# DLRM tower: two groups of row transposes moved forward, lookup 3 between the Gram halves, weights loaded ahead of the second id load

## What was changed

In the first step, groups 2 and 3 of tile 1 are transposed and copied too (`f > 0` instead of `0 < f <= TG + 2`), and in every later step the groups 2 and 3 of tile 1 of the same pair stand at the step's end instead of in the next step. Lookup 3 moves in between the two halves of tile 1's Gram products, the first two groups of tile 0 move ahead, and the two halves of layer 2 are separated by a lookup. ScalarE's copies follow. The load of the ids of tile 1 of pair 1 is issued behind w1, b1 and b2.

```diff
--- before.py
+++ after.py
@@ -222,13 +222,12 @@
             load_next_ids(0, 0)
             for f in range(8, NOH):
                 load_table(f)
-
-            load_next_ids(0, 1)
             sp.dma_start(w1s[:, 0:KC - 1, :], w1[0:(KC - 1) * P, :].rearrange("(c p) n -> p c n", p=P)).then_inc(s_w1, 16)
             for a, b in ((0, LAST_WIDE), (LAST_WIDE, LAST)):
                 sp.dma_start(w1s[a:b, KC - 1, :], w1[(KC - 1) * P + a:(KC - 1) * P + b, :]).then_inc(s_w1, 16)
             sp.dma_start(b1s[:, :], b1).then_inc(s_w1, 16)
             sp.dma_start(b2s[:, :], b2).then_inc(s_w2, 16)
+            load_next_ids(0, 1)
             sp.dma_start(w2s[:, :, :], w2.rearrange("(c p) n -> p c n", p=P)).then_inc(s_w2, 16)
             sp.dma_start(w3s[:, :], w3).then_inc(s_w2, 16)
             with sp.Fori(1, NPAIR - 1) as p:
@@ -408,7 +407,7 @@
                         round_table(1)
                     if f + 2 < NOH:
                         round_table(f + 2)
-                    if 0 < f <= TG + 2:
+                    if f > 0:
                         copy_transposed(0, (f - 1) // TG, (f - 1) % TG)
                     if f == SHARE[SHARE_OF[f]][-1]:
                         copy_lookups(0, SHARE_OF[f])
@@ -419,14 +418,13 @@
 
             def step(p, last):
                 load_next_ids(p, 1)
-                for g in (2, 3, 4):
-                    copy_transposed(p - 1, 1, g)
+                copy_transposed(p - 1, 1, 4)
+                copy_transposed(p, 0, 0)
                 copy_lookups(p, 0)
-                copy_transposed(p, 0, 0)
                 copy_inputs(p - 1, 0)
                 load_dense(p, 0)
+                copy_transposed(p, 0, 1)
                 copy_lookups(p, 1)
-                copy_transposed(p, 0, 1)
                 copy_inputs(p - 1, 1)
                 load_dense(p, 1)
                 copy_transposed(p, 0, 2)
@@ -439,11 +437,13 @@
                 copy_layer(p - 1, 1)
                 copy_transposed(p, 1, 0)
                 copy_lookups(p, 3)
-                copy_layer(p - 1, 2)
                 copy_transposed(p, 1, 1)
                 copy_lookups(p, 4)
+                copy_layer(p - 1, 2)
+                copy_transposed(p, 1, 2)
+                copy_lookups(p, 5)
                 copy_layer(p - 1, 3)
-                copy_lookups(p, 5)
+                copy_transposed(p, 1, 3)
 
             def copy_tile_layer1(c, s):
                 src = xb[c // 2][:, c % 2 * P:c % 2 * P + P] if s == 0 else lb[c]
@@ -459,8 +459,7 @@
                 step(p, False)
             q = NPAIR - 1
             step(q, True)
-            for g in (2, 3, 4):
-                copy_transposed(q, 1, g)
+            copy_transposed(q, 1, 4)
             copy_inputs(q, 0)
             for u in range(2):
                 act.wait_ge(s_l, u + 1)
@@ -577,26 +576,25 @@
                 with pe.If(more):
                     lookup(p, 0)
                 gram_products(p - 1, 0, 0)
-                transpose_rows(p - 1, 1, 2)
+                transpose_rows(p - 1, 1, 4)
                 with pe.If(more):
                     lookup(p, 1)
                 gram_products(p - 1, 0, 1)
-                transpose_rows(p - 1, 1, 3)
-                transpose_rows(p - 1, 1, 4)
                 with pe.If(more):
+                    transpose_rows(p, 0, 0)
                     lookup(p, 2)
                 gram_products(p - 1, 1, 0)
+                with pe.If(more):
+                    lookup(p, 3)
                 gram_products(p - 1, 1, 1)
                 with pe.If(more):
                     step_rest(p)
 
             def step_rest(p):
-                transpose_rows(p, 0, 0)
-                lookup(p, 3)
                 transpose_rows(p, 0, 1)
                 transpose_inputs(p - 1, 0)
+                transpose_rows(p, 0, 2)
                 lookup(p, 4)
-                transpose_rows(p, 0, 2)
                 transpose_inputs(p - 1, 1)
                 lookup(p, 5)
                 transpose_rows(p, 0, 3)
@@ -607,11 +605,13 @@
                 transpose_rows(p, 1, 0)
                 lookup(p, 7)
                 layer2(p - 1, 0)
-                layer2(p - 1, 1)
                 transpose_rows(p, 1, 1)
                 lookup(p, 8)
+                layer2(p - 1, 1)
+                transpose_rows(p, 1, 2)
+                lookup(p, 9)
                 layer3(p - 1)
-                lookup(p, 9)
+                transpose_rows(p, 1, 3)
 
             def tile_layer1(s):
                 pe.wait_ge(s_hf, NPAIR * 2 - 1 + s)
```

## What the kernel has to compute

```python
e = jnp.stack([tbl_f[ids[:, f]] for f in range(27)], axis=1)     # (2048, 27, 128)
interactions = jnp.einsum('bnd,bmd->bnm', e, e)
i, j = jnp.triu_indices(27, k=1)
z = interactions[:, i, j]                                        # (2048, 351)
h = jnp.concatenate([z, dense_ctx], axis=1)                      # (2048, 367)
h = jnp.maximum(h @ W_top1 + b_top1, 0.0)                        # (367, 512)
h = jnp.maximum(h @ W_top2 + b_top2, 0.0)                        # (512, 256)
y = h @ W_top3                                                   # (256, 1)
```

## The kernel as it stood

| what | value |
|---|---|
| time, median of 3 runs (lowest to highest) | 384.32 us (382.85 to 385.24) |
| time of the profiled execution, and its span | 384.32 us, 382.1 us |
| TensorE busy, whole span | 352.5 us (92%) |
| VectorE, ScalarE busy | 260.2 us (68%), 166.1 us (43%) |
| GpSimd busy, 272 gathers, 3.6 to 346 us | 260.7 us (68%) |
| TensorE busy in 40 to 50 us | 8.24 of 10 us |
| TensorE busy in 184 to 340 us | 153.71 of 156 us |
| TensorE busy in 350 to 382 us | 25.51 of 32 us |
| chain that ended last, share by engine | PE 83%, DMA 7%, DVE 5%, issue 2%, ACT 1% |
| TensorE waits for gathered rows | 8.4 us, 6 times |

### One profiled run, no edit

The page is one execution under the profiler, slowest core; times in us unless marked ns, Lnnn a source line. Parts: engine busy times, 40 slices in busy tenths (PEclk is TensorE's granted clock), DMA queues, the critical chain, the costliest instruction groups (busy, mean ns, idle before and its releaser), DMA issues.

```text
span 382.1 us, 15099 instructions
## 1 busy us (share of the span) xinstructions
PE 352.5 (92%) x6337; PEld 326.6 (85%) x6337; DVE 260.2 (68%) x771; ACT 166.1 (43%) x215; POOL 260.7 (68%) x280
## 2 busy tenths in 40 slices
PE   5676897899999999999999999999999999999876
PEld 5566786799989999899989999899989999899766
DVE  2789995597667857696767856795767756793121
ACT  2347711374325451473326541473327542464432
POOL 5777877777777777777777777777777777771000
PEclk9889868999999999999999999999999999999999
DMA  6999763224232323223232323223232325220000
GB/s 160 220 216 205 155 187 91 53 64 87 52 87 54 88 56 83 56 63 78 59 86 50 89 54 85 57 62 78 59 80 57 88 50 89 52 52 21 0 0 3
DMA packets 27048, 30.81 MB, mean 81 GB/s; under 512 B 10181, under 2 KB 21061, under 8 KB 27034
## 3 DMA queue, kind: packets, MB, share of 16 engines
q0 software_dynamic: 8704, 17.84, 18.0%
q1 hardware_dynamic: 6698, 8.01, 9.4%
q10 hardware_dynamic: 11632, 4.76, 6.5%
HBM read 30.55 MB, written 0.05 MB: 80 GB/s over the span
## 4 chain that ended last, share of the span: by engine, by line
PE 83%; DMA 7%; DVE 5%; issue 2%; ACT 1%; SPq 0%
PE xb L501 40%; PE gb L524 14%; PE mb L545 10%; PE tb L509 8%; PE mb L554 6%; DVE onehot L289 3%; DMA idb<-ids_u 2%; DMA raw<-tbl 2%; DMA ids_u<-ids 2%; DVE tab L272 2%; PE mb L536 1%; PE xb L622 1%; PE mb L564 1%; DMA ids<-ids_t 1%; PE mb L648 1%
## 5 line engine op out<-in xcount | busy, mean ns | idle before, releaser
L251 POOL DMA_INDIRECT rows<-tbl,idx x272 | 259.9, 955 | 84.5 <-issue 79.2
L289 DVE TENSOR_SCALAR onehot<-idb,rown 125x256 fp32r<-125x256 uint16 x688 | 212.9, 382 | 69.9 <-PE xb L501 67.1
L501 PE MATMUL xb<-onehot,tab 125*128 125x256 f32 x1408 | 194.5, 294 | 5.5 <-DVE onehot L289 5.5
L501 PEld LDWEIGHTS xb<-onehot,tab 125*128 125x128 f32 x1408 | 180.5, 198 | 7.8 <-issue 4.7
L362 ACT ACTIVATE emb<-tb 128x384 f32<-128x384 f32 (+1 forms) x80 | 85.1, 1088 | 52.5 <-PE tb L509 52.5
L354 ACT ACTIVATE emb<-xb 128x512 f32<-128x512 f32 (+1 forms) x48 | 50.1, 1044 | 72.0 <-PE xb L501 37.2
L524 PE MATMUL gb<-emb 128*32 128x27 f32 x4096 | 55.0, 195 | 9.1 <-issue 3.2
L524 PEld LDWEIGHTS gb<-emb 128*32 128x32 f32 x4096 | 45.5, 108 | 19.4 <-issue 13.6
L509 PE MATMUL tb<-ident,rows 128*128 128x128 f32 x272 | 44.2, 284 | 8.9 <-DMA rows<-tbl,idx 8.4
L509 PEld LDWEIGHTS tb<-ident,rows 128*128 128x128 f32 x272 | 32.0, 144 | 13.8 <-DMA rows<-tbl,idx 9.6
L545 PE MATMUL mb<-h,w1s 128*128 128x256 f32 x168 | 38.7, 379 | 0.0
(11 more groups left out here) (46 smaller groups left out, 69.1 us busy)
## 6 DMA issues: line engine op xcount, KB each, us to landing
idb<-ids_u ACTq DMA_DIRECT2D x14, 320.0 KB
rows<-tbl,idx POOLq DMA_INDIRECT x272
raw<-tbl SPq DMA_DIRECT2D x4, 448.0 KB
raw<-tbl SPq DMA_DIRECT2D x3, 560.0 KB
h<-tbl SPq DMA_DIRECT2D x2, 448.0 KB
h<-tbl SPq DMA_DIRECT2D x1, 560.0 KB
w1s<-w SPq DMA_DIRECT2D x1, 512.0 KB, 3.5
w2s<-w SPq DMA_DIRECT2D x1, 512.0 KB
```

Source lines behind the costliest of these rows:

```text
L251: pool.indirect_dma_start(out=rows[s][:, j, :], out_offset=None, in_=tables[f][:, :], in_offset=bass.IndirectOffsetOnAxis(ap=idx[s][:, f:f ...
L289: ins = dve.tensor_scalar(onehot[slot][:, i, :], these, rown[:, tcol[KT[f]] + t:tcol[KT[f]] + t + 1], None, ALU.is_equal)
L501: ins = pe.matmul(dst, tab[f][:, part, t, :], onehot[slot][:, i, :], start=(t == 0 and part == 0), stop=(t == KT[f] - 1 and part == PARTS ...
```

## A guess before measuring

The prediction took TensorE to bound the steps and a chain of dependent work the last pair's tail. It summed 384.3 us, less 1.6 for the tail, plus 2.1 for the steps, to 384.8 us, range 382.0 to 387.6.

## On the chip

New time over old: 1.0109, so slower.

| what | before | changed |
|---|---|---|
| median of 20 runs (lowest to highest) | 385.05 us (381.18 to 387.63) | 388.67 us (386.51 to 390.74) |
| ratio to before, 95% interval | | 1.0109 [1.0085, 1.0133], or about 4.2 us |
| time and span of the profiled execution | 384.32 us, 382.1 us | 390.47 us, 388.2 us |
| mean step, layer 3 to layer 3, six steps | 42.64 us | 43.76 us |
| end of the last pair's lookup 9 to the end of the span | 23.95 us | 23.34 us |

What follows compares the result with a forecast made beforehand.

Steps and rivals of the forecast that it cites:

- The new wait: In each step, lookup 4 waits for ScalarE's copy of the first lookups, so TensorE stands about 0.5 us.
- The splitting of the Gram products: In each step, splitting the second tile's 256 Gram matmuls into two runs of 128 saves 0.2 us.
- net loss 0.3 us a step, 2.1 us in all: In the seven steps, the wait of lookup 4 less the saving from split Gram products.
- The tail: After the last lookups, fewer transpose copies gain 1.0 us, and work moved into a wait 0.6: 1.6 us.
- The weights' load and the gathers: Earlier weight load counted as nothing: DMA has room there, and gathers lead TensorE by over 10 us.

Runs made afterwards that it cites:

- the best variant: The changed kernel with lookup 3 put back behind both Gram halves and the step's end in about its old shape: 383.44 us, ratio 0.9953.

## Review

### Why the prediction was wrong in its size

The prediction had said 384.8 us, 0.5 us above a base of 384.3 and within 1%, with a range up to 387.6. The kernel took 388.67 us, 1.09% more than before. That it would be slower, and that the steps lose what the tail wins, was forecast; the loss of the steps was several times too small: 1.12 us a step instead of 0.3.

**Main cause.** In every pair's step, lookup 3 now stands between the two halves of the second tile's Gram products, so that the next lookup, 4, must wait for ScalarE's copy; that is 0.6 of the 1.12 us a step. With lookup 3 alone put back the kernel took 383.85 us, no slower than before (ratio 1.0006), and the mean step fell from 43.76 to 43.15 us. The same move made in the kernel before costs 0.7% by itself, and in the best variant, whose steps are as short as before, 1.25%.

Below, a block's time runs from its first record to that of the next block, as a mean of six steps, so that the times of a step add up.

**The new wait: right, a little small.** The prediction had lookup 4 stand 0.5 us for ScalarE's copy of the first lookups, which can start only when the second tile's products are done. TensorE sat idle for 0.37 us a step (2.6 us in seven steps), but the transpose group ahead of lookup 4 takes 0.85 us, and 0.25 with lookup 3 put back: the wait costs 0.60 us a step. The idle time alone says too little, as it leaves out that matmuls in an unbroken stream overlap. The prediction counted nothing between the end of the copy (296.49) and the start of lookup 4 (296.63); these 0.14 us are about what it lacked. With the copy cut to half its lookups the step fell by only 0.22 us; that does not make the wait smaller, as the half copy often started 0.3 us later and lookup 4 was still held up by 0.33 us.

**The splitting of the Gram products: the credit came and was spent.** The prediction credited 0.2 us a step for two runs of 128 instead of one of 256. The second tile's products went from 3.98 to 3.80 us, 0.18 less. But lookup 3, with Gram products behind it, takes 2.10 instead of 2.00 us.

**The step that failed** is "net loss 0.3 us a step, 2.1 us in all": it measured 1.12 us a step, because it set terms at nothing. The largest is the new end of the step. Before, lookup 9 ran straight into the next pair's lookup 0, 36 matmuls in one run; now layer 3 and a transpose group of the next tile stand between, and lookup 0 starts anew. From lookup 7 to the next Gram products this costs 0.30 us (14.62 against 14.32 with the old end). With this end put back as well as lookup 3, the mean step was 42.65 us against 43.15, and the ratio to before 0.9953 against 1.0006; the other 0.2 us of that lie in Gram products, whose gaps vary, and may not be the end's doing. The second term is the first tile's Gram products, which went from 3.60 to 3.82 us; the same products took 3.74 with lookup 3 put back, 3.76 with the step's end put back and 3.65 with both, and the cause stays open. Together: 0.60 for the wait, 0.30 for the end, 0.22 for the first tile's products and 0.10 for lookup 3, less 0.18 for the second tile's products, and 0.08 in smaller blocks, make 1.12.

The Trainium skill, page "TensorE: Matmul & The Clock Gate", section "Step-by-step: what each phase is for", says that the engine pulls weight loads ahead of matmuls under way, so that the next tile's weights load while this one computes. This case's trace agrees for a stream that runs on (a lookup matmul each 0.12 us, with weight loads of 0.20 us each hidden). That the lost overlap of weight loads is what makes the wait cost 0.24 us more than its idle time was not tested here.

**The tail: held, but for one term.** The prediction gave 1.0 us for one transpose copy instead of three behind the last lookups, with VectorE's turn of the Gram buffer as the new last wait, and 0.6 us for a transpose group and layer 3 that pass in front of that wait, 1.6 us in all. The turn did become the releaser, and the way from the end of lookup 9 to the second tile's products shrank from 6.07 to 5.17 us, with the group and layer 3 now inside it. But those products, in two halves in the tail as well, then took 3.01 instead of 2.71 us, and 0.3 us of the gain went; with lookup 3 put back they took 2.71 again. With lookup 3 and the step's end put back, so that the shift of the two groups stands alone, the kernel is 0.47% faster than before (0.17 to 0.77%), or 1.8 us (0.9 us by the medians).

**The weights' load and the gathers: the outcome held as far as can be told, its reason did not.** The prediction counted nothing for issuing the weights' load early, as DMA had room there and the gathers led TensorE by over 10 us. The load was issued at 36 us instead of 50, in a stretch where the DMA engines of the kernel before had a busy share of 0.97 (30 to 40 us), and it took 8.9 instead of 3.5 us to land. Nor did the gathers lead there: the kernel before already waited 1.8 us for gathered rows at 37 us. Still, with the old order put back the kernel took 388.87 us (ratio 1.0079, against 1.0109, not told apart), and it showed a wait of 6.2 us for gathered rows. That wait varies between executions: two kernels with the same first step and the same early load showed 7.2 and 2.6 us.

**What stays open.** The spans of the two profiled executions differ by 6.1 us: 6.7 in the six steps, less 0.6 from the end of the last lookup on. The medians differ by 3.6 us, and the ratio gives 4.2 us (3.3 to 5.1). The profiled execution of the changed kernel was 1.8 us above its median and that of the kernel before 0.7 below, which makes the 2.5 us between 6.1 and 3.6. So the loss in the steps is shown, but the time saved elsewhere in a typical execution is not seen in these two profiles. Where executions differ is seen in one comparison: the kernel with the weights' load put back has the same steps (43.82 us), its profiled span was 3.3 us longer than the changed kernel's, and 2.9 of these had passed by the end of pair 1's last lookup (105.23 against 102.30 us). One profile for each kernel cannot settle more. What can differ there is seen too: behind the wait of 7.2 us for gathered rows the granted clock was 0.66 of full in 40 to 50 us, between the levels of 1.2 and 2.4 GHz, and the lookup behind it took 4.27 us; in the kernel with lookup 3 put back, whose waits there were 2.0 and 0.7 us, the granted clock was 0.94 and such a lookup took 2.63.

### What to carry to other kernels

Before an instruction block is moved on an engine that is always busy, look at what it shielded. Lookup 3 filled the time between the event that releases another engine's copy and the consumer of that copy; taken out, a copy of 1.2 us that had been free came onto the chain. Price a wait by the distance between the starts of the blocks around it, with and without the wait, and not by the idle time that the profile gives: here 0.60 against 0.37 us. Count each place where a long stream is broken, not only the instructions: a new order at the step's end cost 0.30 us a step, 2.1 us in seven steps, more than the tail had to give. And split a change of order into its parts: here the shift of two transpose groups into the first step is worth 0.5%, and the reordering around it cost three times that.

### What the runs showed of the hardware that was not expected

- A lookup matmul (125x128 weights, 256 columns) starts each 0.12 us in an unbroken stream, while its record lasts 0.29 us. So a wait costs more than its idle time: lookup 4 was held up by 0.60, 0.76, 0.59 and 0.33 us a step in four kernels in which the idle time ahead of it was 0.36, 0.52, 0.35 and 0.12, which is 0.21 to 0.25 more each time.
- The chain shows this as a longer run: 16 such matmuls take 1.91 to 1.92 us behind matmuls of full width and 2.16 to 2.19 us behind a wait, a pause at the loop's edge, or the Gram products with 32 weight columns. From start to start, with transposes behind them, they take 1.99 to 2.02 us in either case.
- ScalarE's copy mostly starts 0.4 us after the last Gram product's record ends (294.88 to 295.30), in some steps 0.7, and TensorE's next lookup 0.14 us after the copy ends. Halving a copy of 1.20 us took only 0.22 us from the step, as the half copy started late in four of six steps.
- The weight loads of the Gram products show gaps of 0.15 to 0.20 us ("issue"), five of them in the 256 from 283.57 us of the kernel before, and such gaps in all kernels. They move about from step to step, and with them the length of the steps of the kernel with lookup 3 put back: in its shortest step (42.84 us) the Gram products took 7.44 us, in its longest (43.53 us) 8.14.
- The longest wait for gathered rows in the first step ranged from 2.4 to 7.6 us over the profiled executions of the eight kernels, without a relation to when the weights were loaded.
